# GpSimd's low parts of weights in pieces of at most 512 columns, with a signal between the pieces

## The edit

A new helper cuts each low-part subtraction into equal pieces of at most 512 columns. Each piece but the last raises a semaphore, for which GpSimd waits before it issues the next. 1024 columns become 2 pieces, 1536 become 3, 1760 and 1792 become 4; 512 and fewer stay whole. It is used for all GpSimd low parts but those of the product of value and output weights (L437). The small load of the gate weights now raises the semaphore of the load before it, in place of one of its own, and the two that wait for it wait for both loads.

```diff
+            def low_parts(out, whole, high):
+                w = whole.shape[1]
+                n = -(-w // 512)
+                for j in range(n):
+                    c = slice(j * w // n, (j + 1) * w // n)
+                    ins = pool.tensor_tensor(out[:, c], whole[:, c], high[:, c], ALU.subtract)
+                    if j < n - 1:
+                        pieces[0] += 1
+                        ins.then_inc(low_piece, 1)
+                        pool.wait_ge(low_piece, pieces[0])
+                return ins
...
-                pool.tensor_tensor(wq16[k][i][1], wq_part[k][i], wq16[k][i][0], ALU.subtract).then_inc(wq_lo_g, 1)
+                low_parts(wq16[k][i][1], wq_part[k][i], wq16[k][i][0]).then_inc(wq_lo_g, 1)
... (the same for gu, wv and wo, wd, wkT0, wkT1)
-            sp.dma_start(gwT[:, :, :], gwt).then_inc(ld_gw, 16)
+            sp.dma_start(gwT[:, :, :], gwt).then_inc(ld_wkT1, 16)
...
-            pe.wait_ge(ld_gw, 16)
+            pe.wait_ge(ld_wkT1, 32)
...
-                act.wait_ge(ld_wkT1, 16)
+                act.wait_ge(ld_wkT1, 32)
```

More of the change, by code:

```diff
@@ L237, in build @@
         ld_ff = [sem("ld_fc"), sem("ld_pj")]
-        ld_gu, ld_gw, ld_wd, stored = [sem("ld_gate"), sem("ld_up")], sem("ld_gw"), sem("ld_wd"), sem("stored")
-        idz, consts, v_chain, g_chain = sem("idz"), sem("consts"), sem("v_chain"), sem("g_chain")
+        ld_gu, ld_wd, stored = [sem("ld_gate"), sem("ld_up")], sem("ld_wd"), sem("stored")
+        idz, consts, v_chain, g_chain, low_piece = [sem(n) for n in ("idz", "consts", "v_chain", "g_chain", "low_piece")]
         ln_var, ln_rstd, xn_ready, xnT_ps, xnT_ready = [sem(n) for n in (
@@ L400, in _ @@
             pool.wait_ge(consts, 4)
+            pieces = [0]
+            def low_parts(out, whole, high):
[9 more added lines that the diff above has]
+                return ins
             def ln_pow(n):
@@ L425, in gu_low @@
                 pool.wait_ge(gu_hi, KK * w + k + 1)
-                pool.tensor_tensor(gu16[w][k][1], gu_sb[:, w, k, :], gu16[w][k][0], ALU.subtract).then_inc(gu_lo, 1)
+                low_parts(gu16[w][k][1], gu_sb[:, w, k, :], gu16[w][k][0]).then_inc(gu_lo, 1)
             def value_low(g):
@@ L431, in value_low @@
                 for w, (hi, lo) in ((wv_part[g], wv16[g]), (wo_part[g], wo16[g])):
-                    ins = pool.tensor_tensor(lo, w, hi, ALU.subtract)
+                    ins = low_parts(lo, w, hi)
                 ins.then_inc(vo_low, 1)
@@ L440, in wd_low @@
                 pool.wait_ge(wd_hi, i + 1)
-                pool.tensor_tensor(wd16[i][1], wd_part[i], wd16[i][0], ALU.subtract).then_inc(wd_lo, 1)
+                low_parts(wd16[i][1], wd_part[i], wd16[i][0]).then_inc(wd_lo, 1)
             ln_pow(0)
@@ L446, in wkT0_lower @@
                 pool.wait_ge(wkT0_high, i + 1)
-                pool.tensor_tensor(wkT0_16[i][1], wkT0_part[i], wkT0_16[i][0], ALU.subtract).then_inc(wkT0_low, 1)
+                low_parts(wkT0_16[i][1], wkT0_part[i], wkT0_16[i][0]).then_inc(wkT0_low, 1)
             wq_low(0, 0, 0)
@@ L470, in _ @@
             pool.wait_ge(wkt_hi, 1)
-            pool.tensor_tensor(wkT1_16[1], wkT1_sb, wkT1_hi, ALU.subtract).then_inc(wkt_lo, 1)
+            low_parts(wkT1_16[1], wkT1_sb, wkT1_hi).then_inc(wkt_lo, 1)
             pool.wait_ge(mask_ready, 1)
```

## The computation

```
x = x + xattn0(layernorm(x), ctx)       # 16 heads of 128, RMS norm of q and k, softmax over 1500 keys, @ Wo
x = x + ffn0(layernorm(x))              # quantized activations, ternary weights 256 -> 1024 -> 256, gelu
x = x + xattn1(layernorm(x), ctx, mask) # 16 query heads on 8 key/value heads, masked softmax, @ Wo
x = x + moe(layernorm(x))               # 8 experts of 176 and 352 shared columns: silu(x @ gate) * (x @ up) @ down, top 2
```

## Where the time went without the edit

| | |
|---|---|
| the profiled execution | 226.98 us; span of the slowest core (5) 224.9 us, of the 8 cores 219.2 to 224.9 us |
| busy | PE 178.0 us (79%), DVE 163.1 (73%), ACT 136.9 (61%), POOL 111.1 (49%) |
| chain that ended last | DVE 37%, PE 24%, ACT 17%, issue 10%, DMA 6%, POOL 2% |
| running maximum from SBUF alone, 125x448 (L1350 macc<-S, x6) | shortest 608 ns, median 1882, longest 2908 |
| subtraction with an operand in PSUM, 125x672 (L1367, x26) | shortest 841 ns, median 844, longest 855 |
| L1307, 125x48 (x4) | shortest 188 ns, median 370, longest 1195 |
| other VectorE means | 128x448 from SBUF (L1583) 612 ns; 128x2048 compare (L1446) 2232 ns, x2 |
| GpSimd low parts | 128x1760 (L426) 3534 ns; 128x1024 (L410) 2273; wvo (L437), 128x512: eight in 8.95 us |
| GpSimd behind its own signal | L395 sat idle 0.24 us for L393 |

### One profiled run, no edit

The page is one execution under the profiler, slowest core; times in us unless marked ns, Lnnn a source line. Parts: engine busy times, 40 slices in busy tenths (PEclk is TensorE's granted clock), DMA queues, the critical chain, the costliest instruction groups (busy, mean ns, idle before and its releaser), DMA issues.

```text
span 224.9 us, 4518 instructions; the slowest of 8 cores (219.2 to 224.9 us)
## 1 busy us (share of the span) xinstructions
PE 178.0 (79%) x1817; PEld 142.1 (63%) x1817; DVE 163.1 (73%) x296; ACT 136.9 (61%) x250; POOL 111.1 (49%) x77
## 2 busy tenths in 40 slices
PE   6698764995988878588598777895589798689695
PEld 6355442673755768578476335695489787579494
DVE  2539899389979989889967597339854958873364
ACT  2587947664556879977081657267557796845152
POOL 2034683563459549369993400499106529065200
PEclk9999995898899999999999799799769999999999
DMA  4999855997000560000000000499200000000000
GB/s 99 241 286 229 323 154 143 338 323 312 0 3 0 189 277 3 0 3 0 0 4 0 3 3 0 156 312 411 88 0 0 3 0 3 1 0 3 0 3 13
DMA packets 6445, 22.09 MB, mean 98 GB/s; under 512 B 1317, under 2 KB 3353, under 8 KB 5401
## 3 DMA queue, kind: packets, MB, share of 16 engines
q1 hardware_dynamic: 6425, 21.81, 29.6%
HBM read 21.75 MB, written 0.06 MB: 97 GB/s over the span
## 4 chain that ended last, share of the span: by engine, by line
DVE 37%; PE 24%; ACT 17%; issue 10%; DMA 6%; SPq 3%; POOL 2%; POOLq 0%; DVEq 0%; ACTq 0%
DVE macc L1350 8%; DMA wq_sb<-wq 6%; PE banks L603 6%; DVE S L1331 4%; ACT S L989 4%; PE banks L505 4%; DVE S L1367 4%; DVE ssq L1301 3%; ACT S L1030 3%; PE banks L574 3%; PE banks L530 3%; PE banks L656 2%; DVE ff_region L1452 2%; ACT tneg L1046 2%; POOL ff_region L441 2%
## 5 line engine op out<-in xcount | busy, mean ns | idle before, releaser
L603 PE MATMUL banks<-ctxN,S 125*112 125x129 f32 x384 | 53.6, 283 | 7.4 <-ACT S L989 7.4
L603 PEld LDWEIGHTS banks<-ctxN,S 125*112 125x112 f32 x384 | 46.7, 181 | 11.1 <-ACT S L989 10.2
L574 PE MATMUL banks<-qk,ctxT 128*125 128x224 f16 x288 | 37.2, 271 | 7.8 <-DVE S L1331 5.9
L530 PE MATMUL banks<-key_region,ctxT 128*125 128x512 f16 x144 | 39.9, 421 | 2.8 <-DVE ctxT L1555 2.1
L574 PEld LDWEIGHTS banks<-qk,ctxT 128*125 128x125 f16 x288 | 31.2, 143 | 11.0 <-DVE S L1331 7.3
L989 ACT ACTIVATE S<-S 125x672 f32<-125x672 f32 x32 | 24.0, 761 | 17.6 <-DVE S L1367 17.5
L530 PEld LDWEIGHTS banks<-key_region,ctxT 128*125 128x125 f16 x144 | 20.7, 152 | 16.0 <-issue 5.6
L1367 DVE TENSOR_TENSOR S<-S,banks 125x672 f32<-125x672 f32 x26 | 21.8, 846 | 3.0 <-ACT msp L984 2.0
L1030 ACT ACTIVATE S<-banks,mbias 125x224 f32<-125x224 f32 x48 | 18.2, 455 | 8.7 <-PE banks L574 8.6
L426 POOL TENSOR_TENSOR key_region<-key_region,gu_hi_sb 128x1760 f16<-128x1760 f32 x4 | 14.0, 3534 | 18.8 <-ACT gu_hi_sb L961 18.8
L410 POOL TENSOR_TENSOR wq_sb<-wq_sb,wq_hi 128x1024 f16<-128x1024 f32 x7 | 15.8, 2273 | 12.5 <-ACT wq_hi L953 12.5
(11 more groups left out here) (202 smaller groups left out, 372.2 us busy)
## 6 DMA issues: line engine op xcount, KB each, us to landing
wq_sb<-wq SPq DMA_DIRECT2D x8, 512.0 KB, 13.5
key_region<-gu SPq DMA_DIRECT2D x2, 1760.0 KB, 16.4
vo_region<-wo SPq DMA_DIRECT2D x1, 2048.0 KB, 13.2
key_region<-wo SPq DMA_DIRECT2D x1, 2048.0 KB, 8.0
ff_region<-wd SPq DMA_DIRECT2D x1, 1664.0 KB, 7.9
key_region<-wk SPq DMA_DIRECT2D x4, 256.0 KB, 11.7
key_region<-wkt SPq DMA_DIRECT2D x2, 512.0 KB, 12.4
ff_region<-fct SPq DMA_DIRECT2D x1, 1024.0 KB, 15.3
```

The source lines that it names most:

```text
L530: mm = pe.matmul(b[0:KP, :], ctxT16[:, lc, t * KP:(t + 1) * KP], wk16[:, lw, g * HG * HD:(g + 1) * HG * HD], start=(n == 0), stop=(n == 2))
L574: mm = pe.matmul(b[0:KP, j * QG:(j + 1) * QG], ctxT16[:, lc, t * KP:(t + 1) * KP], qk16[:, lq, c], start=(n == 0), stop=(n == 2))
L603: mm = pe.matmul(averages[:, j, :], S[:, u % 2, t, j * 2 * T:(j + 1) * 2 * T], ctxN[:, t, :], start=(t == 0), stop=(t == KT - 1))
```

## Timing with the edit

The kernel now needs 1.2% less time.

The change makes the kernel a little faster: the ratio is 0.9883, 95% interval 0.9836 to 0.9931. Executions of every kernel here are now and then some per cent slower, and all ratios compare only runs that are not. The medians of all 23 runs each are 227.22 us after (222.71 to 231.94) and 229.35 us before (225.05 to 235.95). The ratio's 1.17% of 229.35 us is 2.7 us. In the profiled execution after (224.02 us, spans 216.6 to 222.3 us) cores 4 and 5 show a lower granted clock than the others, 0.861 and 0.830, so rows of after are read on core 0. All lines of the kernel behind the new helper have numbers higher by 15: L1350 is now L1365, L1446 is L1461, L1452 is L1467.

The account below looks back on a forecast made before the run. The prediction took the chain of waits to run often through VectorE, held up by GpSimd. Savings of 1.2, 0.7, 0.5 and 1.2 us, 3.6 together, off the profiled 226.98 gave about 223.4 us, range 219.5 to 227.5.

Parts of the forecast that it names:

- The main cause: VectorE instructions on SBUF alone wait for a running GpSimd instruction to end; pieces shorten that from up to 3.5 us to about 1.
- a sum of 3.6 us: Expected saving on the path: 1.2 us from 27.05, 0.7 at 107.36, 0.5 near 176 and 1.2 at 188.49.
- the first layer's first queries: Stretch from 27.05 to 34.05 us, where key halving still blocks: about 1.2 us saved.
- the compare of the feed-forward weights with their threshold: At 107.36 us, an instruction of 3.19 us against some 1.27 unhindered: about 0.7 us saved.
- The cost: About 31 cuts at some 0.3 us, 9 us of GpSimd, nearly all where its next user comes much later.
- The terms in the second attention: 0.5 us saved near 176 and 1.2 us at the running maximum at 188.49, whose 2.3 us wait shrinks to perhaps 0.5.
- The later maxima that the longer GpSimd list was feared to meet: Running maxima after the one at 188.49: smaller waits expected there; meeting more maxima would make the kernel end slower.
- The slower outcome that was held possible: Longer GpSimd stretches meet more maxima and the compares at 119.71: some 235 us; slower by over 2% had chance 0.05.
- The signal's gap: Between GpSimd's pieces, a gap of some 0.24 us was said to let VectorE in.

## Afterwards

### Why the prediction was right about the cause and wrong about the size

**The main cause, as measured.** GpSimd's 1760-column subtractions for the expert weights kept VectorE's running maximum of the second attention waiting inside its instruction. Cutting them shortened two of these maxima from 2.10 to 1.47 us and from 2.91 to 1.18, and two stretches of the second attention by 0.57 and 1.69 us, 2.26 together. With these four subtractions alone in pieces the kernel had a ratio of 0.9827 to the time before (interval 0.9712 to 0.9942); with pieces everywhere else and these four whole it had 1.0119 (1.0012 to 1.0226). With nearly all of their work left out, both maxima took 0.62 to 0.63 us. The prediction had named this mechanism, and that VectorE instructions with an operand in PSUM, where TensorE's products lie, are spared (841 to 855 ns beside the longest GpSimd instructions). The Trainium skill states the same in "SBUF — State Buffer", section "Who interferes with whom": a VectorE instruction with two SBUF inputs and a GpSimd instruction that reads SBUF use one read interface, and the later one is blocked until the other is done. The trace agrees: the maximum ended 0.49 us after GpSimd's subtraction, and unhindered it takes 0.61.

**The step that failed: the sum was taken off one profiled execution.** The forecast was 223.4 us, that execution's 226.98 less a sum of 3.6 us. But 226.98 lay 3.7 us under the stated median of 230.67, and 23 runs of the kernel before have a median of 229.35. Against those medians the forecast said 3.2% or 2.6% faster, where its own sum was 1.6%; measured were 1.17%, 2.7 us. The sum should have been taken off the same median that the result is held against. Off the stated 230.67 it gives 227.1 us beside 227.22 measured, but in part by luck, since the 23 runs put the kernel before at 229.35. The chances fitted the sum and not the point: they gave more to a change within 2% (0.53) than to a faster kernel (0.42).

**The sum itself was somewhat too large, in its terms ahead of the second attention.** By the medians of the cores its four stretches became shorter by 0.61, 0.10, 0.57 and 1.69 us, 3.0 us where it had 3.6. For the first layer's first queries 1.2 us were expected and 0.61 measured (6.88 to 6.27 us). The term was read on the slowest core, where this stretch took 9.42 us; the other seven had 6.9, without its long waits. For the compare of the feed-forward weights with their threshold 0.7 us were expected net. Its instruction did fall to 1.37 us, from 2.1 to 3.2 by core. From its start to the next layer norm 1.2 us were saved on the three cores where it had taken 3.2, the slowest core among them, and 0.1 on the five where it had taken 2.1. Whether these savings reach the end isn't shown: what lies between varies by some microseconds from core to core, and with them alone the kernel was not faster.

**The cost was not off the path everywhere.** The prediction held that nearly all low parts are used much later. But the cut subtractions of queries and keys kept GpSimd busy until the step behind the compare, which makes the feed-forward weights ternary, and its second instruction went from 1.27 to 2.00 us: part of a wait was moved from one VectorE instruction to a later one. For the expert weights the claim held: the stretch from the first down-weight subtraction to the last norm, in front of the experts, is 14.33 us before and 14.35 after.

**The terms in the second attention were right or a little small:** 0.5 us expected and 0.57 measured, 1.2 expected and 1.69 measured. The later maxima that the longer GpSimd list was feared to meet took 0.62 to 0.68 us.

**TensorE's clock had no term.** Before, the granted clock fell to 0.50 for some 3 us behind the longest maximum on four of eight cores, which cost about 1.0 us each. After the change the six cores with the higher clock keep 1.00 there, but three of the eight took 14.7 to 14.8 us behind the last layer norm, at a granted clock of 0.88, where 13.3 is usual. From the first expert subtraction to the end of the span the mean of the eight cores fell by 2.0 us, from 54.9 to 52.9, a little less than the two stretches gave.

**The slower outcome that was held possible**, some 235 us from cuts that cost without shortening a wait, didn't come: two whole expert subtractions take 7.02 us and their eight pieces 9.14, about 0.35 us for each of six cuts, near the estimate of 0.3, but off the path.

**The signal's gap was given a part that it doesn't need.** The prediction said that the gap behind a signal, some 0.24 us, lets VectorE in. With the expert weights in pieces without a signal between them the maxima took 1.26 and 0.96 us, and the stretches were as short.

### What to carry to other kernels

Where VectorE instructions on SBUF alone vary in length at one shape, look for the GpSimd instruction whose end they share; cutting that one bounds the wait by a piece, but count which VectorE instruction the longer list meets next, for a wait can move rather than go. Cut where the wait holds back a chain: here four instructions alone gave a gain like that of all, and the others alone gave none. Take a forecast off the median of runs, and read a term on more than the slowest core, whose rows show the longest waits of that core and not the usual ones.

### What the runs showed that was not expected

- A wait on VectorE can go along with a fall of TensorE's clock. Before, TensorE idled 2.35 to 2.37 us behind the 2.91 us maximum on all eight cores, and on four of them its granted clock then went to 0.50 for some 3 us, which cost about 1.0 us: 15.3 against 14.3 us up to the last layer norm on three of them. With pieces everywhere but for the expert weights the idle time was the same and the clock fell on seven of eight; with pieces for the expert weights alone it idled 0.63 us and the clock stayed at 1.00 on all eight. What decides between cores with the same idle time was not found.
- The fall of the clock can come later instead. Behind the last layer norm no core of the kernel before lost its clock; with the change three of eight did, with pieces for the expert weights alone two, without a signal four and with the low parts left out six, each some 1.5 us longer there. Why it came there more often was not tried.
- The end of a GpSimd instruction does not always let VectorE in. Before, at the start of the second attention, core 0 ran eight 512-column subtractions (1.12 us each), which the change leaves as they were:

```profile
146.93 5.61 POOL L437 TENSOR_TENSOR vo_region<-vo_region 128x512 f16<-128x512 f32 x5
...
150.97 2.06 DVE L1350 TENSOR_TENSOR macc<-S 125x448 f32<-125x448 f32 x1 [0.95 <-ACT S L1030]
```

  A maximum that started at 150.97 ended at 153.03, so it got in about when the last subtraction ended (152.54), and not at the end of the one before it (about 151.42). What decides this was not tried.
